# A recommendation tower on one core: the expansion's bias written by ScalarE instead of matmuls, and the merging of the weights reordered

### What is the reference?

```python
e = stack([tbl_f[ids[:, f]] for f in range(26)], axis=1)       # 512 x 26 x 64
x = layer_norm(dense @ Wd.T, gd, bd)                           # 512 x 128
y = layer_norm(einsum('bnd,ed->bne', e, Ws), gs, bs)           # 512 x 26 x 128
y = layer_norm(einsum('bne,pn->bep', y, Wsi), gsi, bsi)        # 512 x 128 x 32
T = concat([x[:, None, :], swapaxes(y, 1, 2)], axis=1)         # 512 x 33 x 128
Z = einsum('bnd,bmd->bnm', T, T)                               # lower triangle: 528 values
z = layer_norm(Z[:, TRIL_I, TRIL_J] @ Wl.T, gl, bl) * mask     # 512 wide, 384 in use
h = relu(concat([z, dense], axis=1) @ W_top1 + b_top1)
h = relu(h @ W_top2 + b_top2)
out = h @ W_top3
```

### Which lines change?

The bias is made once as a float32 tile of 128 x 32 and written to PSUM by ScalarE, 512 values wide, for each half of each unit; the matmuls and the preparation of their nine rows go. ScalarE scales the merged weights earlier within step 2, and VectorE merges them in step 2 in place of step 3. The loads of `w1s` wait for the gathers of the sixth unit.

```diff
 sync:
+            sp.wait_ge(gathered[5], 16 * kof(5)[1])
             for c in range(KD):
 tensor:
-            def expand_bias(u):
-                ...
-                    pe.matmul(pv[:, s, :], bs9[half, :], ws9r[half, :, :].rearrange("p b q -> p (b q)"),
-                              start=True, stop=False)
             def expand(u):
                 pe.wait_ge(wt_ready, u + 1)
                 for s in range(2):
                     half = slice(D * s, D * s + D)
-                    pe.matmul(pv[:, s, :], wvf[half, :], wt[u % 2][half, :], start=False, stop=True
-                              ).then_inc(v_done, 1)
+                    pe.wait_ge(bias_put, 2 * u + s + 1)
+                    pe.matmul(pv[:, s, :], wvf[half, :], wt[u % 2][half, :], start=False, stop=True,
+                              skip_group_check=True).then_inc(v_done, 1)
+            def bias_column():
+                pe.wait_ge(ld_bs, 16)
+                pe.matmul(pw[0][:, 0:1], rest[0:1, 0:E], pb("one", slice(0, 1)), start=True, stop=True
+                          ).then_inc(setup_pe, 1)
 ...
                 if 0 < i < NU:
-                    expand_bias(i)
                     expand(i)
 scalar:
+            def put_bias(u, s):
+                if u == 0:
+                    act.wait_ge(setup_v, V["bias"])
+                    act.wait_ge(dense_ready, s + 1)
+                else:
+                    act.wait_ge(t_ready, 2 * u - 1 + s)
+                act.activation(pv[:, s, :].rearrange("p (b q) -> p b q", q=PR),
+                               bias[:, :].unsqueeze(1).broadcast_to([P, UR, PR]), ACT.Copy).then_inc(bias_put, 1)
 ...
+                if i == 2:
+                    scale_merged(0)
+                    scale_merged(1)
+                    scale_merged(2)
+                    scale_merged(3)
                 if 0 <= i + 2 < NU:
                     embt_copy(i + 2)
 ...
                 if i == -2:
                     dense_copy(1)
+                    put_bias(0, 0)
+                    put_bias(0, 1)
                     x_norm()
                 if 0 <= i - 1 < NU:
                     z_copy(i - 1)
                     zx_copy(i - 1)
+                if -1 <= i and 0 < i + 1 < NU:
+                    put_bias(i + 1, 0)
+                    put_bias(i + 1, 1)
                 if 0 < t and k == 0:
                     relu1_tile(t - 1)
                 if 0 < t and k == 2:
                     relu2(t - 1)
 ...
-                if i == 2:
-                    scale_merged(0)
-                    scale_merged(1)
-                    scale_merged(2)
-                    scale_merged(3)
 vector:
-            def split_bias():
-            ...
-            def bias_products():
-            ...
+            def bias_rows():
+                dve.wait_ge(setup_pe, PES["bs"])
+                done("bscol", dve.tensor_copy(bscol[:, :], pw[0][:, 0:1]))
+                done("bias", dve.tensor_scalar(bias[:, :], rest[:, E:E + PR], bscol[:, :], None, ALU.mult))
 ...
                 if 0 < i < NU:
                     scale_y(i, 0)
                     scale_y(i, 1)
+                if i == 2:
+                    merge_weights()
                 if 0 <= i + 2 < NU:
                     products(i + 2)
 ...
-                if i == 3:
-                    merge_weights()
```

More of the change, by code:

```diff
@@ L158, in build @@
         rest = sb("rest", [P, E + PR])
[L159 to L162, removed]
+        bscol = sb("bscol", [P, 1])
+        bias = sb("bias", [P, PR])
         wsum = sb("wsum", [P, PR])
@@ L221, in build @@
         stored = sem("stored")
+        bias_put = sem("bias_put")
         def kof(u):
@@ L248, in build @@
             "wsum1", "wmean1", "wsc", "selsum", "selmean", "selc", "g2", "sel0", "wvf", "wsum", "wsumsum",
-            "wmean", "rest0", "part0", "left0", "part1", "left1", "part2", "xst", "xmv", "xinv", "xnmr", "bs9_0", "ws9_0", "bs9_1", "ws9_1",
-            "bs9_2", "ws9_2", "bs9_s1", "ws9_s1", "ws9r", "g31", "sel", "gibj", "gjbi", "gij", "mxi", "mxj", "mxs", "mxx",
+            "wmean", "rest0", "xst", "xmv", "xinv", "xnmr", "g31", "bscol", "bias", "sel", "gibj", "gjbi", "gij", "mxi", "mxj", "mxs", "mxx",
             "mx", "win0", "win1", "win2", "win3", "below", "gab", "gall", "gma", "gboth",
@@ L253, in build @@
         PES = numbered(
-            "wsct", "g", "x", "g31", "xt", "xs", "wx")
+            "wsct", "g", "x", "g31", "bs", "xt", "xs", "wx")
         AS = numbered(
@@ L355, in contract @@
                 if u < 2:
-                    pe.wait_ge(setup_v, V["sel" if u else "sel0"])
+                    pe.wait_ge(setup_v, V["sel"] if u else V["bias"])
                 if u:
@@ L556, in _ @@
             last_scale()
+            bias_column()
             dense_rows(0)
@@ L574, in _ @@
                     x_sums()
-                    expand_bias(0)
                     expand(0)
@@ L1073, in _ @@
             wsi_sums()
-            split_bias()
             x_stats()
             x_factors()
-            bias_products()
             last_scale()
+            bias_rows()
             for i in range(-2, NU + 1):
```

### Where does the old version spend its time?

The page is one execution under the profiler, slowest core; times in us unless marked ns, Lnnn a source line. Parts: engine busy times, 40 slices in busy tenths (PEclk is TensorE's granted clock), DMA queues, the critical chain, the costliest instruction groups (busy, mean ns, idle before and its releaser), DMA issues.

```text
span 176.2 us, 5300 instructions
## 1 busy us (share of the span) xinstructions
PE 148.2 (84%) x2211; PEld 101.9 (58%) x2211; DVE 114.7 (65%) x269; ACT 68.1 (39%) x184; POOL 104.1 (59%) x112
## 2 busy tenths in 40 slices
PE   0598999989629773899889999999999998879594
PEld 0373645556416543555659766496976656664592
DVE  0778674987553489646988874598887559740410
ACT  2103754135712841333733444273353536420121
POOL 6777777777777777777777777777777000000000
PEclk9999999999975999699999999999999999999999
DMA  5956665575345411111111111111111000000000
GB/s 170 320 163 208 178 174 148 116 179 124 82 107 146 151 26 22 34 22 34 22 29 33 27 29 29 27 28 30 28 31 27 14 0 4 4 6 0 0 0 0
DMA packets 6965, 12.21 MB, mean 69 GB/s; under 512 B 2445, under 2 KB 2701, under 8 KB 6718
## 3 DMA queue, kind: packets, MB, share of 16 engines
q1 hardware_dynamic: 3470, 8.41, 15.7%
q0 software_dynamic: 3328, 3.41, 10.3%
q10 hardware_dynamic: 144, 0.05, 0.1%
HBM read 11.87 MB, written 0.00 MB: 67 GB/s over the span
## 4 chain that ended last, share of the span: by engine, by line
PE 46%; POOL 19%; DVE 13%; issue 11%; ACT 5%; DMA 4%; ACTq 0%; DVEq 0%; POOLq 0%
POOL emb L320 18%; PE po L434 9%; PE pq L347 6%; PE pw L367 5%; PE ph L468 5%; PE pv L389 4%; PE ph L480 4%; PE pg L406 3%; DVE vary L857 3%; DMA emb<-table,idx 3%; PE pg L421 2%; PE pq L338 2%; DVE prod L837 2%; DVE var L841 2%; DVE mw L1056 2%
## 5 line engine op out<-in xcount | busy, mean ns | idle before, releaser
L320 POOL DMA_INDIRECT emb<-table,idx x104 | 100.9, 970 | 32.1 <-issue 31.2
L857 DVE TENSOR_REDUCE vary<-sq 128x16 f32<-128x512 f32 x32 | 20.4, 677 | 14.0 <-ACT sq L660 14.0
L367 PE MATMUL pw<-sel,emb 128*128 128x192 f32 (+4 forms) x128 | 21.6, 312 | 2.0 <-DVE emb L849 1.2
L660 ACT ACTIVATE sq<-pv 128x512 f32<-128x512 f32 x32 | 17.3, 591 | 13.4 <-PE pv L389 13.4
L367 PEld LDWEIGHTS pw<-sel,emb 128*128 128x128 f32 x128 | 19.1, 190 | 4.6 <-DVE emb L849 2.6
L867 DVE TENSOR_TENSOR tt<-pv,invy 128x512 f32<-128x512 f32 x32 | 20.6, 686 | 0.6
L347 PE MATMUL pq<-g,embt 128*128 128x128 f32 x104 | 16.8, 305 | 3.6 <-ACT embt L643 3.2
L347 PEld LDWEIGHTS pq<-g,embt 128*128 128x128 f32 x104 | 14.6, 210 | 6.8 <-ACT embt L643 4.6
L406 PEld LDWEIGHTS pg<-tt 128*32 128x32 f32 x1024 | 11.3, 109 | 12.4 <-issue 12.1
L837 DVE TENSOR_TENSOR prod<-pq,emb 128x384 f32<-128x384 f32 (+1 forms) x16 | 9.5, 591 | 13.7 <-PE pq L347 13.7
L648 ACT ACTIVATE std<-var,a_sb 128x6 f32<-128x6 f32 (+1 forms) x16 | 4.8, 300 | 33.4 <-DVE var L841 33.4
(11 more groups left out here) (138 smaller groups left out, 204.6 us busy)
## 6 DMA issues: line engine op xcount, KB each, us to landing
wl<-wlt SPq DMA_DIRECT2D x8, 256.0 KB, 3.2
emb<-table,idx POOLq DMA_INDIRECT x104, 2.9
mw<-wlt SPq DMA_DIRECT2D x4, 256.0 KB, 3.3
wb<-wlt SPq DMA_DIRECT2D x3, 256.0 KB, 3.5
w1s<-w SPq DMA_DIRECT2D x3, 256.0 KB, 2.9
b_sb<-pack_b SPq DMA_DIRECT2D x1, 648.5 KB, 6.7
dts<-denset SPq DMA_DIRECT2D x1, 512.0 KB, 5.5
w1s<-w SPq DMA_DIRECT2D x1, 512.0 KB, 7.5
```

The source lines that it names most:

```text
L320: pool.indirect_dma_start(emb[:, k, :], None, table, bass.IndirectOffsetOnAxis(ap=idx[:, k:k + 1], axis=0)).then_inc(gathered[u], 16)
L367: mm = pe.matmul(pw[(t * UPT + mm_) % 2][:, (lo - UR * mm_) * PR:(hi - UR * mm_) * PR], lhs, sel[:, c, lo - b0:hi - b0, :].rearrange("p j ...
L660: act.activation(sq[:, s, :], pv[:, s, :], ACT.Square, scale=float(PR) ** -0.5).then_inc(sq_ready, 1)
L857: dve.tensor_reduce(vary[u % 2][:, s * UR:(s + 1) * UR], sq[:, s, :].rearrange("p (b q) -> p b q", q=PR), AX.X, ALU.add).then_inc(vary_rea ...
```

### How long did it take before?

| what | value |
|---|---|
| time, median of 3 runs | 177.4 us (176.9 to 177.74) |
| time of the profiled execution | 178.01 us |
| its span | 176.2 us, granted TensorE clock 0.971 |
| TensorE matmuls busy | 148.2 us, 84% |
| VectorE busy | 114.7 us, 65% |
| ScalarE busy | 68.1 us, 39% |
| GpSimd busy | 104.1 us, 59% |
| one gather, issue to landing | median 2.9 us |
| chain that ended last | PE 46%, POOL 19%, DVE 13%, issue 11%, ACT 5%, DMA 4% |

### What happened to the run time?

Slower: a run takes 0.95% more time than it did.

| what | before | after |
|---|---|---|
| time, median | 177.43 us (176.9 to 177.74, 4 runs) | 179.37 us (178.76 to 180.12, 4 runs) |
| ratio to before | | 1.0095, 95% interval 1.0058 to 1.0133 |
| profiled execution | 178.01 us, span 176.2 us | 178.76 us, span 177.0 us |

The change made the kernel about 1% slower. The profiled execution after is the fastest of its four (the spans of the others were 177.2, 178.0 and 178.3 us), while the one before is longer than all four runs before; so the two profiles lie 0.75 us apart and the medians 1.94 us. Ratios leave out executions over 1.5% above the fastest of the same kernel, so a ratio need not be the quotient of the medians.

What follows compares the result with a forecast made beforehand. Bound in turn by row gathers, a pass of dependent steps per unit of 32 batch rows, and TensorE's queue; 177.4 - 3.1 gained early + 1.3 lost in the tail = 175.6 us, 8 in 10 between 173.6 and 177.4 us.

Steps and rivals of the forecast that it cites:

- the lead of 3.1 us: From the fifth unit's wait on: of more than 6 us gained, gathers let about 3 us survive to the thirteenth unit.
- The loss in the tail: At the last expansion, behind bias, second ReLU and third layer (0.6, 0.6, 0.5 us), less 0.39 us saved: 1.3 us lost.
- the bfloat16 matmuls: The nine-row matmuls in each unit's turn on TensorE: dropping them saves about 0.39 us per unit.
- The strongest way to slower: TensorE, waiting on gathers in every unit, falls to its lower clock, and ReLU delays hit both tiles: 178.6 us; slower 0.11.
- The more than 6 us that the gathers were said to cap: Held-back loads, moved merging and scaling, and dropped matmuls together, before the gathers' pace of 1.25 us each limits the gain.
- The merging of the weights: Moved into TensorE's wait for the fifth unit's rows: 2.73 us of VectorE come off the path at 66.42 us.
- The held-back loads: At the fifth unit, where TensorE waits 4.38 us for rows: holding back the w1s load should return 1 to 2 us.
- The bias itself: Two ScalarE writes per unit, priced at 0.58 us by a copy of the same shape, fitting idle time in most units.

Runs made afterwards that it cites:

- the new order alone: The kernel before with scaling and merging in step 2 and the w1s loads after the sixth unit's gathers, bias left on TensorE: 177.89 us, ratio 0.9983.

### Why was the prediction wrong?

The forecast was 175.6 us, between 173.6 and 177.4, as the sum of 3.1 us gained early and 1.3 us lost late; measured were 179.37 us, a ratio of 1.0095 (1.0058 to 1.0133). A unit is 32 batch rows, numbered from 0 to 15; its expansion is the matmuls to which the bias belongs. The second ReLU and the third layer belong to the linear layers of the tile before, which run between the units.

**The main cause.** In the third step of a tile ScalarE wrote the next unit's bias ahead of the second ReLU. The bias writes wait until VectorE has scaled the unit, so the ReLU, whose own input had been ready for 2.84 us, waited too; TensorE's third layer waited for the ReLU and the next expansion stood behind that layer. TensorE idled for 2.21 us at the last such place, and the expansion of unit 15 came 7.85 us after that of unit 14 in place of 6.16. With the ReLU moved ahead of the bias writes, and nothing else changed, the kernel took 177.51 us, a ratio to before of 0.9966 (0.9932 to 1.0). With only that wait added to the kernel before it took 179.58 us, 1.0106 (1.006 to 1.0153). One takes the loss away, the other makes it.

**The step that failed** is the lead of 3.1 us that was to last to the end. With the ReLU moved ahead, so that its loss is gone and the rest of the change stays, the ratio of 0.9966 is a gain of some 0.6 us (none to 1.2). The loss in the tail was forecast by the right mechanism, at 1.3 us, but the order of the two in ScalarE's queue is worth 1.0095 / 0.9966 = 1.013, about 2.3 us (an estimate; by the two intervals some 1.4 to 3.2). So about 2.5 us of the miss of 3.8 us lie in the lead and about 1 us in the tail.

**The lead of 3.1 us** was measured at the wrong unit and from a miscounted gather, the forecast's own way of finding what the gathers leave. The gather at 46.03 us was taken for the last of the fifth unit, but it is the 33rd; the 34th and last was issued at 47.30 us. Short stretches above the pace of 1.25 us were not counted either. So the last gather of unit 12 was put at 111.0 us and was issued at 113.26. Issue and use of the rows of units 12 and 14, first before, then after:

```profile
113.26 0.94 POOL L320 DMA_INDIRECT emb<-table,idx  x1 [0.30 <-issue]
...
117.18 0.60 PE L338 MATMUL pq<-a_sb,emb 128*128 128x128 f32 x4
...
128.53 0.94 POOL L320 DMA_INDIRECT emb<-table,idx  x1 [0.30 <-issue]
...
131.43 0.49 PE L338 MATMUL pq<-a_sb,emb 128*128 128x128 f32 x3
```

```profile
113.41 0.95 POOL L319 DMA_INDIRECT emb<-table,idx  x1 [0.30 <-issue]
...
115.84 0.66 PE L337 MATMUL pq<-a_sb,emb 128*128 128x128 f32 x4 [1.84 <-DMA emb<-table,idx]
...
128.45 0.95 POOL L319 DMA_INDIRECT emb<-table,idx  x1 [0.30 <-issue]
...
130.93 0.55 PE L337 MATMUL pq<-a_sb,emb 128*128 128x128 f32 x3 [0.62 <-DMA emb<-table,idx]
```

Where TensorE waited for these rows, after, it went on 2.43 and 2.48 us behind their last gather. Before, it came 3.92 us behind it at unit 12 and 2.90 us at unit 14, so by an estimate about 1.5 and 0.4 us could be gained there, and not 3. In the kernel after the expansion of unit 5 came 4.41 us earlier than before, that of unit 10 still 3.46, that of unit 11 only 0.82, and that of unit 14 1.06: the wait of 1.84 us for unit 12's rows, and one of 0.62 us for the second ReLU, stand between the expansions of units 10 and 11. The smallest slack along the units is the cap, and it was there to be read before. The Trainium skill, "Perfetto Trace Analysis", section "DMA Instruction — SWDGE (GPSIMD)", says that such an instruction's end is the end of descriptor generation and not of the data's movement. The trace after agrees: the last gather of unit 14 took 0.95 us on GpSimd, and the rows were there 1.5 us behind its end.

**The loss in the tail** was 7.85 - 6.16 = 1.69 us in that step of the profiled execution. One term of its 1.3 us was mis-sized: 0.39 us were taken off for the bfloat16 matmuls. From the start of its turn at unit 15 to the products behind it the expansion took 1.18 us with them (149.76 to 150.94) and 1.06 us without (150.62 to 151.68), so 0.12 us were saved. With that the forecast's own sum, 0.6 us of bias, 0.6 of ReLU and 0.5 of the third layer, gives 1.6 us, and the traces show it: from the end of VectorE's scaling to those products it is 2.81 us after and 1.24 before.

What else the 2.3 us hold is open. The forecast's sum had nothing for the clock, and in three of four traces with this wait the granted clock averaged 0.72 to 0.82 over the 6 us from 150 us on, so part of that stretch ran at 1.2 GHz and not at 2.4. The third layer then took 1.01 us in place of 0.60 and the expansion about 2 us in place of 1.1 where the clock was lowest, and the rest of the tail lasted 0.6 to 0.9 us longer than in the kernel after. The trace of the kernel after, of the fastest of its four executions, shows 1.00 there. Whether the other three had the fall is not shown: their clocks over the whole span were 0.971, 0.970 and 0.962, against 0.970 in the traced one. With the bias writes alone, the order as before, the traced execution took 179.86 us at 0.971, and two others took 179.87 and 179.47 us at 0.988, so executions as slow had a higher mean clock, and how much the fall adds is not settled. The Trainium skill, "TensorE: Matmul & The Clock Gate", section "What's actually happening", says that the engine's clock is gated down when it has been idle and released by activity, and that the exact point varies between executions of one kernel. The traces fit: 0.94 and 0.74 around and behind an idle 2.21 us in one kernel, 1.00 behind the same 2.21 us in another; no kernel here has two traces that would show it for one.

**The strongest way to slower**, 178.6 us, named the lower clock, but put its cause in the waits for gathers in every unit. In the kernel after TensorE waited 1.54, 0.58, 1.84 and 0.62 us for the gathers of units 8, 10, 12 and 14, and the granted clock was 1.00 from 75 to 165 us. Where the clock fell late, in three other kernels, it was around and behind the ReLU's wait.

**The more than 6 us that the gathers were said to cap** are not borne out. With the eight gathers of one unit left out the changed kernel took 0.9877 of the time before and the kernel before 0.9889: even with that limit moved away by some 9 us the change gains nothing, the ReLU's loss included. Adding back the 1.3% that the ReLU's place is worth leaves about 1.4%, 2.5 us, as an estimate. The kernel before gained 1.1% from fewer gathers, so its faster executions seem to run close to the same limit; no trace here shows where.

**The merging of the weights**, 2.73 us of VectorE, was to move into TensorE's wait for the fifth unit's rows. It began at 51.73 us, 0.27 us behind the end of that wait, and the 2.56 us of ScalarE's scaling ahead of it delayed the copy of the fifth unit's transposed rows, for which TensorE waited 0.81 us.

**The held-back loads** were to return 1 to 2 us at the fifth unit. Its transposes started at 51.46 us in place of 51.81, but at 50.79 us in the kernel that kept the early loads and had the bias writes. Counted from that unit's last gather, TensorE went on 4.51 us later before and 3.81 us after; with the loads early in three other kernels it was 2.96, 3.06 and 5.07 us, with the loads late in the new order alone 2.39 us. That leans towards the late loads, but executions differ by more than the effect, so it is not settled. The new order alone gave a ratio of 0.9983 (0.9941 to 1.0025).

**The bias itself** on ScalarE is about neutral: 593 ns for one write (0.58 us was the estimate), 18.0 us in all, and with the ReLU ahead of it no loss. TensorE's busy time fell by only 1.1 us: the bfloat16 matmuls had been busy for 6.5 us in all, but the float32 matmuls of the expansion were busy for 17.2 us behind them and for 20.1 us without them.

### What carries over to other kernels?

Before putting an operation into an in-order queue, look at what stands behind it there: it passes its own wait on to instructions whose inputs are ready, and to the engines that wait for these. When a bound of another engine caps a gain, read the slack at each step up to the end, and take the smallest one. When a forecast makes TensorE idle, ask also what its clock does behind the gap.

### What did the runs show of the hardware?

Around an idle stretch of 1.69 to 2.21 us the granted TensorE clock fell in three traces, to an average of 0.72 to 0.82 from 150 to 156 us, and in another kernel's trace the same 2.21 us left it at 1.00. Gathers of 128 rows of 64 float32 values took GpSimd 0.94 us each and were issued every 1.25 us; where TensorE waited for one late in the kernel, it went on 2.4 to 2.5 us behind the issue. A ScalarE write of a 128 x 32 float32 tile, repeated to 128 x 512 in PSUM, took 593 ns, about as much as a copy of that shape out of PSUM (582 ns).
